# Two mixture-of-experts stages on one core: bias rows gathered per slot and added by VectorE, in place of bias products on TensorE

## The edit

The bias products, their selector and the bf16 parts with all that prepares them are taken out. GpSimd gathers, for each slot, the expert's up bias (128 times the same 4 KB row) and its down bias (128 times the same 1 KB row) onto all partitions by two further indirect DMAs, into two buffers each, two slots ahead. VectorE adds the up bias as it takes each bank from PSUM (`biased`) into `slot_h`; ScalarE's activation and VectorE's gate then read `slot_h` in place of PSUM. VectorE's copy of the down sum becomes an add. In the first layer ScalarE's order of `up_hi` and `active` is changed.

```diff
             def up(k, parity):
...
-                        product(pe, psum[:, c, :], ..., kb == 0, False)
-                    pe.matmul(psum[:, c, :], one(sel_rows[:, e, :]), bias_rows24[:, cols], start=False, stop=True).then_inc(
-                        s.h_ready, 1)
+                        ins = product(pe, psum[:, c, :], ..., kb == 0, kb == KD - 1)
+                    ins.then_inc(s.h_ready, 1)
...
             def down_(k):
...
-                pe.matmul(o, one(sel_rows[:, e, :]), bias_rows24[:, 1024:1024 + D], start=False, stop=True).then_inc(s.y_ready, 1)
+                ins.then_inc(s.y_ready, 1)
...
             def active(k, c):
-                a.wait_ge(s.h_ready, begun["h_ready"] + k * 2 + c + 1)
+                a.wait_ge(s.h_biased, begun["h_biased"] + k * 2 + c + 1)
                 if x == "L1_ffn":
-                    a.activation(slot_h[:, c * BANK:(c + 1) * BANK], psum[:, c, :], ACT.Relu).then_inc(s.h_kept, 1)
+                    cols = slice(c * BANK, (c + 1) * BANK)
+                    a.activation(slot_h[:, cols], slot_h[:, cols], ACT.Relu).then_inc(s.h_kept, 1)
                 else:
-                    a.activation(slot_silu[:], psum[:, 0, :], ACT.Silu).then_inc(s.silu_kept, 1)
+                    a.activation(slot_silu[:], slot_h[:, BANK:2 * BANK], ACT.Silu).then_inc(s.silu_kept, 1)
...
                 else:
+                    if not last:
+                        up_hi(k + 1, 0, 1 - parity)
                     active(k, 0)
                     if not last:
-                        up_hi(k + 1, 0, 1 - parity)
+                        up_hi(k + 1, 1, 1 - parity)
                     active(k, 1)
-                    if not last:
-                        up_hi(k + 1, 1, 1 - parity)
                     split_down(k, first)
...
+            def biased(k, c, parity, half):
+                if c == 0:
+                    v.wait_ge(s.up_bias_loaded[parity], begun["bias_loaded"][parity] + (half + 1) * 16)
+                v.wait_ge(s.h_ready, begun["h_ready"] + k * 2 + c + 1)
+                to = c if x == "L1_ffn" else 1 - c
+                v.tensor_tensor(slot_h[:, to * BANK:(to + 1) * BANK], psum[:, c, :],
+                                bias_up[:, parity, c * BANK:(c + 1) * BANK], ALU.add).then_inc(s.h_biased, 1)
             def gated(k):
...
-                v.tensor_tensor(slot_h[:, 0:BANK], psum[:, 1, :], slot_silu[:], ALU.mult).then_inc(s.h_kept, 1)
+                v.tensor_tensor(slot_h[:, 0:BANK], slot_h[:, 0:BANK], slot_silu[:], ALU.mult).then_inc(s.h_kept, 1)
             def keep_y(k, parity, half):
...
-                v.tensor_copy(slot_y[:, parity, :], psum[:, 5, 0:D]).then_inc(s.y_kept, 1)
+                v.wait_ge(s.down_bias_loaded[parity], begun["bias_loaded"][parity] + (half + 1) * 16)
+                v.tensor_tensor(slot_y[:, parity, :], psum[:, 5, 0:D], bias_down[parity][:], ALU.add).then_inc(s.y_kept, 1)
             def step(k, parity, half, first=False, last=False):
                 if not last:
                     keep_x(k + 1, 1 - parity)
+                biased(k, 0, parity, half + (1 - parity if not isinstance(k, int) or k > 1 else 0))
+                if x == "L1_ffn":
+                    biased(k, 1, parity, 0)
+                if not last:
                     up_lo(k + 1, 0, 1 - parity)
                 if x == "L2_ffn":
+                    biased(k, 1, parity, 0)
                     gated(k)
                 if not last:
                     up_lo(k + 1, 1, 1 - parity)
...
+            def load_up_bias(k, parity):
+                p.indirect_dma_start(bias_up[:, parity, :], None, d[MOE[x][1]],
+                                     bass.IndirectOffsetOnAxis(slot_expert[:, k:k + 1].bitcast(U32), 0)).then_inc(
+                    s.up_bias_loaded[parity], 16)
+            def load_down_bias(k, parity):
+                p.indirect_dma_start(bias_down[parity][:], None, d[MOE[x][3]], ...)
...
             p.wait_ge(s.placed, begun["placed"] + 1)
+            for k in range(2):
+                load_up_bias(k, k)
+                load_down_bias(k, k)
             for k in range(SLOTS):
...
                 if k + 3 < SLOTS:
                     p.wait_ge(s.x_turned, begun["x_turned"] + k + 2)
                     load(k + 3, (k + 3) % 2)
+                if k + 2 < SLOTS:
+                    p.wait_ge(s.h_biased, begun["h_biased"] + 2 * k + 2)
+                    load_up_bias(k + 2, k % 2)
                 p.wait_ge(s.y_kept, begun["y_kept"] + k + 1)
                 store(k, k % 2)
+                if k + 2 < SLOTS:
+                    load_down_bias(k + 2, k % 2)
```

More of the change, by code:

```diff
@@ L115, in build @@
         first, second = choice[:, 0], choice[:, 1]
-        expert_pick = keep("expert_pick", [P, E])
         gate = keep("gate", [P, TILES, 2])
@@ L234, in build @@
         made = Area(z.at)
-        split_f = made("split_f", [80, 2, 3, P])
-        split_b = made("split_b", [80, 2, 3, P], BF16)
         before = made("before", [P, P])
@@ L241, in build @@
         expert_w = m("expert_w", [P, E * 4096])
-        sel_rows = m("sel_rows", [P, E, P], BF16)
-        bias_rows24 = m("bias_rows24", [P, 1024 + D], BF16)
+        bias_up = m("bias_up", [P, 2, 1024])
+        bias_down1 = m("bias_down1", [P, D])
         router_raw = m("router_raw", [P, KD, E])
@@ L272, in build @@
         ht_rest = m6("ht_rest", [P, BANK])
+        bias_down = [m6("bias_down0", [P, D]), bias_down1]
         assert max(m5.at, m6.at) <= shared_at
@@ L341, in build @@
         mask_dram = nc.dram_tensor("mask_dram", [NP, N], BF16).ap()
-        bias_scratch = nc.dram_tensor("bias_scratch", [2, 3, E * 10, P], BF16).ap()
         stage_done = sem("stage_done")
@@ L450, in build @@
             r_loaded = sem("moe_r_loaded")
-            b_spread = sem("moe_b_spread")
+            up_bias_loaded = [sem(f"moe_up_bias_loaded{i}") for i in range(2)]
+            down_bias_loaded = [sem(f"moe_down_bias_loaded{i}") for i in range(2)]
             item_ready = sem("moe_item_ready")
@@ L465, in build @@
             down_loaded = sem("moe_down_loaded")
-            sel_ready = sem("moe_sel_ready")
+            h_biased = sem("moe_h_biased")
             w_hi = sem("moe_w_hi")
@@ L489, in build @@
             y_loaded = [sem(f"y_loaded{i}") for i in range(NG)]
-            b_loaded = sem("b_loaded")
-            b_split = sem("b_split")
-            b_placed = sem("b_placed")
         class zs:
@@ L1255, in first_vector @@
                     v.tensor_tensor(zw_lo[:], zw_raw[:], zw_hi[:].bitcast(F32), ALU.subtract).then_inc(s.w_step, 1)
-            if moe_layers:
-                split_biases(v)
             v.wait_ge(ns.w_split, 1)
@@ L1405, in build @@
         SPLIT_DOWN = {"L1_ffn": True, "L2_ffn": False}
-        moe_counts = dict(w_loaded=16 * E, down_loaded=16 * E, b_spread=16 * 6, sel_ready=2, item_ready=len(TURNS) + 1, item_hi=len(TURNS),
+        moe_counts = dict(w_loaded=16 * E, down_loaded=16 * E, h_biased=2 * SLOTS, item_ready=len(TURNS) + 1, item_hi=len(TURNS),
                           logits=1, gap=1, gap_exp=1, chosen=1, counted=1, placed=1, rows_stored=16, hot_ready=2, mapped=1,
@@ L1412, in build @@
             mb[x] = {name: i * n_ for name, n_ in moe_counts.items()}
-            mb[x].update(r_loaded=32 * i)
+            mb[x].update(r_loaded=32 * i, bias_loaded=[16 * i * ((SLOTS + 1) // 2), 16 * i * (SLOTS // 2)])
         def load_router(q, x):
@@ L1420, in load_router @@
                     s.r_loaded, 16)
[L1422 to L1443, removed]
         def load_up(q, x, e):
@@ L1454, in build @@
                     "L2_ffn": min(E, (k_at - shared_at) // (4 * UP)) if "L2_gnn" in stages else 0}
[L1456 to L1465, removed]
         def store_rows(q, x, rows_base):
@@ L1543, in up @@
             def up(k, parity):
-                e = expert(k)
                 pe.wait_ge(s.xt_lo, begun["xt_lo"] + k + 1)
@@ L1550, in up @@
                     for kb in range(KD):
-                        product(pe, psum[:, c, :], pairs(xt_hi, xt_lo)(slice(None), parity, kb, slice(None)),
-                                pairs(up_hi_of[x][parity], up_lo_of[x][parity])(slice(None), kb, cols), kb == 0, False)
-                    pe.matmul(psum[:, c, :], one(sel_rows[:, e, :]), bias_rows24[:, cols], start=False, stop=True).then_inc(
-                        s.h_ready, 1)
+                        ins = product(pe, psum[:, c, :], pairs(xt_hi, xt_lo)(slice(None), parity, kb, slice(None)),
+                                      pairs(up_hi_of[x][parity], up_lo_of[x][parity])(slice(None), kb, cols), kb == 0, kb == KD - 1)
+                    ins.then_inc(s.h_ready, 1)
             def turn_h(k):
@@ L1576, in down_ @@
                 for b in range(split, HB):
-                    pe.matmul(o, ht_rest[:, (b - split) * P:(b - split + 1) * P], one(down[x][:, e, b, :]), start=b == 0, stop=False)
```

(25 more changed lines are left out.)

## The computation

```python
def _L1_ffn_ref(x, Wr, br, W1, b1, W2, b2):      # D 256, F 1024, E 8, K 2
    ...
    for e in range(E):
        h = jax.nn.relu(t @ W1[e] + b1[e])
        y = h @ W2[e] + b2[e]
        out = out + combine[:, e:e + 1] * y

def _L2_ffn_ref(x, Wg, Wgu, bgu, Wd, bd):        # hidden 512, gated
    ...
    gu = jnp.einsum('nd,edh->enh', xf, Wgu) + bgu[:, None, :]
    g, u = jnp.split(gu, 2, axis=-1)
    h = jax.nn.silu(g) * u
    eo = jnp.einsum('enh,ehd->end', h, Wd) + bd[:, None, :]
    out = jnp.einsum('end,ne->nd', eo, comb)
```

## The kernel as it stood

| what | value |
|---|---|
| the profiled execution's own time, and its span | 1303.41 us, 1301.7 us |
| TensorE, VectorE, ScalarE, GpSimd busy over the span | 85%, 61%, 43%, 26% |
| first expert layer, 244 to 475 us: TensorE, VectorE, ScalarE, GpSimd busy of 231.0 us; granted clock | 222.4, 146.1, 156.9, 64.7 us; 0.97 |
| second expert layer, 629 to 812 us: the same of 183.0 us | 171.9, 113.5, 101.9, 56.8 us; 0.97 |
| start of one `keep_y` copy to the next, first layer | 302.65 to 310.34: 7.69 us; over one turn of the loop 7.59 us on TensorE (302.45 to 310.03) |
| the same, second layer | 701.72 to 707.46: 5.74 us |
| gather of 128 rows of 1 KB (`slot_x`), issue to landing | 2.7 / 3.1 / 4.0 us (min / median / max) |
| queue q0 (software, used by the gathers) | 19.77 MB, 4.8% of 16 engines' span |

### One profiled run, no edit

The page is one execution under the profiler, slowest core; times in us unless marked ns, Lnnn a source line. Parts: engine busy times, 40 slices in busy tenths (PEclk is TensorE's granted clock), DMA queues, the critical chain, the costliest instruction groups (busy, mean ns, idle before and its releaser), DMA issues.

```text
span 1301.7 us, 20236 instructions
## 1 busy us (share of the span) xinstructions
PE 1101.3 (85%) x6536; PEld 952.8 (73%) x6568; DVE 792.3 (61%) x1746; ACT 557.3 (43%) x911; POOL 336.0 (26%) x286
## 2 busy tenths in 40 slices
PE   6669997399999964897599998499989995888998
PEld 4548997288888853897377776389978994778886
DVE  8876565666666638674666664744554676554443
ACT  1134333276777633772355563343333343443110
POOL 2141331122332212540133332013302233061011
PEclk9869998599999985897699999699999997889999
DMA  8503833611111122605211111422114212041010
GB/s 292 185 3 117 306 105 104 224 33 32 32 38 34 32 78 88 255 22 184 74 49 44 44 46 54 154 68 78 43 65 160 83 35 101 1 122 32 25 33 29
DMA packets 58330, 114.14 MB, mean 88 GB/s; under 512 B 8919, under 2 KB 40069, under 8 KB 57493
## 3 DMA queue, kind: packets, MB, share of 16 engines
q1 hardware_dynamic: 47764, 90.58, 20.3%
q0 software_dynamic: 7648, 19.77, 4.8%
q10 hardware_dynamic: 2848, 2.88, 0.6%
HBM read 91.26 MB, written 21.95 MB: 87 GB/s over the span
## 4 chain that ended last, share of the span: by engine, by line
PE 61%; issue 16%; DVE 9%; DMA 5%; POOL 4%; ACT 2%; SPq 1%; POOLq 0%; another core or an unknown queue 0%; DVEq 0%; ACTq 0%
PE psum L571 14%; PE psum L573 13%; PE psum L572 13%; PE psum L1577 7%; PE psum L750 3%; PE psum L1560 3%; POOL probs L1068 3%; PE psum L1175 2%; DMA x_rows<-normed 2%; PE psum L1553 1%; DVE normed L595 1%; PE psum L1540 1%; POOL sorted_rows L2410 1%; DVE stats L578 1%; PE psum L622 1%
## 5 line engine op out<-in xcount | busy, mean ns | idle before, releaser
L1797 DVE TENSOR_TENSOR w_up_lo<-expert_w,w_up_hi 128x1024 fp32r<-128x1024 f32 x116 | 142.0, 1225 | 82.0 <-ACT w_up_hi L1627 78.2
L968 DVE TENSOR_TENSOR pt_lo<-psum,pt_hi 128x512 fp32r<-128x512 f32 x132 | 81.1, 641 | 138.3 <-ACT pt_hi L861 138.3
L1068 POOL TENSOR_TENSOR probs<-probs,adj_rows 128x1354 f32<-128x1354 f32 x33 | 96.0, 2908 | 250.7 <-ACT probs L831 250.7
L571 PE MATMUL psum<-values_hi,pt_hi 128*128 128x256 f32 x484 | 142.7, 295 | 12.7 <-DVE pt_lo L968 12.6
L861 ACT CAST pt_hi<-psum 128x512 fp32r<-128x512 f32 x132 | 68.7, 551 | 183.3 <-PE psum L750 175.4
L1627 ACT CAST w_up_hi<-expert_w 128x1024 fp32r x116 | 121.3, 1048 | 42.0 <-DVE target_row L1787 26.7
L573 PE MATMUL psum<-values_hi,pt_lo 128*128 128x256 f32 x484 | 137.8, 285 | 0.0
L572 PE MATMUL psum<-values_lo,pt_hi 128*128 128x256 f32 x484 | 137.4, 284 | 0.0
L1886 POOL DMA_INDIRECT y_rows<-slot_y,target_row x58 | 57.3, 988 | 270.7 <-DVE slot_y L1824 270.7
L1577 PE MATMUL psum<-expert_w,ht_rest 128*128 x464 | 110.4, 381 | 0.8 <-ACT ht_rest L1656 0.8
L571 PE MATMUL psum<-w_up_hi,xt_hi 128*128 128x512 f32 x232 | 108.9, 469 | 1.5 <-issue 1.1
(11 more groups left out here) (409 smaller groups left out, 2834.6 us busy)
## 6 DMA issues: line engine op xcount, KB each, us to landing
adj_rows<-in_adj SPq DMA_DIRECT2D x30, 677.0 KB, 4.6
expert_w<-in_L_ffn_W SPq DMA_DIRECT2D x16, 1024.0 KB, 10.5
expert_w<-in_L_ffn_Wgu SPq DMA_DIRECT2D x8, 1024.0 KB, 8.4
adj_t_rows<-in_adj_t SPq DMA_DIRECT2D x10, 677.0 KB, 8.0
gathered<-y_rows SPq DMA_DIRECT2D x8, 512.0 KB, 5.7
expert_w<-in_L_ffn_Wd SPq DMA_DIRECT2D x8, 512.0 KB, 10.2
routed_raw<-in_f_routed_out SPq DMA_DIRECT2D x4, 1024.0 KB, 9.1
mask_dram<-mask_bias SPq DMA_DIRECT2D x10, 338.5 KB, 6.3
```

The costliest lines, as they stand in the source:

```text
L571: eng.matmul(o, lhs[0], rhs[0], start=start, stop=False)
L968: v.tensor_tensor(pt_lo[:, n_ % NPT, 0:w_ * P], psum[:, turn_bank(x, n_), 0:w_ * P], pt_hi[:, n_ % NPT, 0:w_ * P].bitcast(F32), ALU.subtra ...
L1068: ins = p.tensor_tensor(probs[:, r % NPROB, 0:N], probs[:, r % NPROB, 0:N], adj_rows[:, r % NADJ, :], ALU.mult)
L1797: v.tensor_tensor(up_lo_of[x][parity][:, :, cols], up_w[:, e, :, cols].rearrange("p o k n -> p (o k) n"), up_hi_of[x][parity][:, :, cols]. ...
```

## A guess before measuring

TensorE was taken to pace both expert layers, with late gathers holding the second after the change. From 1306 us, 14 saved in the first layer and 25 lost in the second gave 1317 us, range 1284 to 1334.

## Timing with the edit

The kernel now needs 1.7% more time.

The changed kernel takes 1325.54 us (median of 4 runs, 1322.87 to 1328.01) against 1305.99 us for the kernel before on the same chip: a ratio of 1.0166 by the record, 95% interval 1.0142 to 1.0189 (the two medians alone give 1.0150). It is slower. The profiled execution spans 1323.2 us against 1301.7.

A forecast was written before the change was run, and what follows sets the result against it.

The forecast's parts named there:

- TensorE paces both layers: Both expert layers: TensorE sets the pace; dropping its bias products saves about 0.57 us per slot, at most 33 us.
- The first layer saves 14 us although VectorE fills up: First expert layer: VectorE's work grows to about 6.6 us in a 7.0 us slot, TensorE still leads, 14 us saved.
- A ring of gathers: First expert layer: the second layer's chain of sums, scatter and gathers, without the gate, gives 6.4 us and stays hidden.
- The second layer is held by the late up-bias gather: Second expert layer: GpSimd's program order delays the up-bias gather; 6.7 us per slot against 5.74, about 25 us lost.
- the ring's length: Second expert layer: from a slot's first sum until the up-bias gather lands, about 13.4 us for two slots.
- First sum to kept sum: VectorE, second expert layer: from a slot's first sum to its kept sum, 4.9 us.
- The credit of 3 us that was given for overlap: Second expert layer: overlap of VectorE's instructions could cut the loss from 28 us to about 25 us.
- Scatter to up-bias gather: GpSimd, second expert layer: indirect transfers follow each other by 1.30 us, so the up-bias gather starts at about 9.1 us.
- Landing: Up-bias gather, second expert layer: 3.1 us of a 1 KB gather plus 1.2 us for 384 KB more.
- The strongest way to the other side: Gathers land in time, VectorE alone limits the second layer at about 5.3 us, giving 1280 us; faster had chance 0.33.

## Looking back

### Why the prediction was right, and where its sizes were off

The main cause of the loss is GpSimd's program order in the second expert layer. The gather of a slot's up bias stands behind the scatter of the slot before, the down-bias gather and the row gather, and the scatter waits for a sum that VectorE keeps last in its step. With the scatter and its down-bias gather put one turn later, and nothing else changed, the kernel took 1297.5 us in place of 1325.5: from 1.7% slower than before to 0.6% faster (ratio 0.9937, 0.9908 to 0.9967), with the 28 steps of that layer down from 193.7 to 163.7 us. The bytes of the gathers are not the main cause: with the up-bias rows cut from 4 KB to 1 KB and the order kept, the kernel still took 1319.5 us. Nor do VectorE's added sums make these 28 us, since they are all there in the 1297.5 us; what they cost stands further below.

**TensorE paces both layers, and a bias product costs what the ends of neighbours step by: 0.57 us per slot, at most 33 us.** Right. With the products taken out of the kernel before and no bias added, it took 1276.2 against 1304.9 us, 28.7 us less, 0.59 us per slot in the first layer and 0.51 in the second. The forecast called 33 us the most.

**The first layer saves 14 us although VectorE fills up.** Right: its 28 steps went from 213.0 to 198.6 us, and TensorE is busy 150.0 of 150.0 us in its middle. VectorE's work, put at 6.6 us of a slot, is 6.2 (130.2 of 150 us busy, a slot of 7.09). A ring of gathers runs here too, meaning a chain of waits that comes back to the same instruction two slots later: sum, kept sum, scatter, gathers, landing, sum. That it stays hidden was forecast with room, at 6.4 us per slot. In truth it nearly closed: a median landing of 5.4 us, where 4.3 was put, ends about 0.15 us ahead of the sum that needs it, on a slot of 7.1 us. So that the gathers cost nothing here was partly luck.

**The second layer is held by the late up-bias gather.** Right as a mechanism; the steps of the ring are in the trace in the order foreseen. The term that was mis-sized is the ring's length: 13.4 us for two slots, against 14.33 measured.

- First sum to kept sum: 4.9 us forecast from busy times, 5.30 measured. The sequencer's pieces between VectorE's instructions (0.26 and 0.17 us ahead of the two low parts, 0.1 between a sum and the gate that reads it) outweigh the overlap, 0.08 us where it occurs. The credit of 3 us that was given for overlap went the wrong way.
- Scatter to up-bias gather: 3.9 forecast (three steps of 1.30), 4.09 measured, with a row gather of 1.22 us.
- Landing: 4.3 forecast, 4.65 from issue to the sum that waited. Its two parts missed in opposite ways: a gather of 1 KB bias rows lands after 3.8 us, not after the 3.1 of the slot rows, and the 384 KB more add 0.9 us, not 1.2.

So the layer lost 32.9 us over its steps, and 2.4 more were lost in the stretch ahead of its first scatter, where 25 were forecast; the total came out 8.5 us above the forecast of 1317.

The landing of the larger gather was put together from that of a 1 KB gather and the queue's rate. The Trainium skill, DMA: Bandwidth & Descriptors, "Anatomy of one DMA — SWDGE (gpsimd) path", gives a fixed 2.0 us plus bytes at 436 GB/s, by which 384 KB more are an estimated 0.9 us. The trace agrees on that slope in the second layer (4.7 against 3.8 us) and shows a third more in the first (5.4 against 4.2). It does not agree on the fixed part: with the bytes taken off at that rate, 2.8 us from issue are left of the 3.1 us of the slot rows, and 3.5 to 4.2 us of the bias rows' landings.

**The strongest way to the other side: if the gathers land in time, VectorE limits the second layer at about 5.3 us and the kernel takes 1280.** Its condition was brought about by the moved scatter, and its price was wrong: 6.0 us per slot and 1297.5. GpSimd's four transfers fill these 6.0 us too, but with the bias gathers of each layer's first two slots alone the step stayed 6.0 and the kernel took 1299.9 us, so it isn't the gathers. The chain of waits goes round through both engines: first sum, low part, second sum and gate on VectorE, then turning and six products on TensorE, 6.05 us. An engine's busy time was taken for the ring it stands in: VectorE is busy 101.6 of 120 us there, 5.1 us of a slot. Putting both sums and the gate ahead of the low part left 6.1 us per slot and 1298.4 us; the ring then ran through the low part, twelve products, the second sum and the gate. That some order of VectorE's breaks the ring is thus not shown.

So the gain of about 14 us that the second layer shows with the products taken out alone (146.4 us over its steps against 160.8) was lost twice. The ring through both engines took it and 3 us more (163.7 against 160.8 us before), and the late gather another 30.

### What to carry to other kernels

When a transfer is added to an engine that issues several per turn, write down what stands ahead of it in that engine's program, back to the wait that starts them, add up issue and landing, and compare with the turns that its buffers allow; a buffer two slots ahead is worth less than two slots if the issue stands behind a wait of the slot before. When work moves from a pacing engine into the path between two engines (product, sum, activation, gate, product), price the ring by its latency, waits for issue included, and not the engine by its busy time. Here the loss by the first was undone by program order alone. Count the issuing engine's own time as well: four gathers or scatters of 128 rows start 1.25 to 1.30 us apart at the closest here, so by estimate some 5.1 us of a turn go to them at the least.

### What the runs showed of the hardware that was not expected

- The landing of a gather goes little with its bytes: 128 rows of 1 KB landed in 3.1 us (slot rows) and 3.8 to 4.2 us (one bias row 128 times), 128 rows of 4 KB, four times the bytes, in 4.7 to 5.4 us (one bias row 128 times). Why one row 128 times lands later than 128 rows wasn't tried.
- The up-bias gather occupied GpSimd for a median of 1.92 us in the first layer and 1.09 us in the second, with rows of the same size and number. The second layer's down-bias gather occupied it for 0.97 us, and for 1.65 with the scatter moved. What makes the difference wasn't tried.
- VectorE's 128x512 operations cost the same from PSUM and from SBUF: 0.683 us for the sum that reads PSUM, 0.692 for the gate that now reads SBUF on both sides, 0.689 when it read PSUM.
